# A transformer tower on one core: split opening loads, a reordered hand-over, and a head's output copy on VectorE

## The edit

The opening's doubled loads become two DMAs of 64 partitions each, and their order is gamma, then the second batch's `x`, then the wide weights. The layer norm's scale and offset of the variance move from two GpSimd operations to one on VectorE. GpSimd's four bias additions move behind the first two heads' maxima. The hand-over's order is rewritten on TensorE, VectorE and ScalarE. A head's output copy moves from ScalarE to VectorE (except the last), and its block 0 of value products from step 2 to step 3. The work put into the last heads comes one or two steps sooner, and the first turn of the logits moves into the last step. `turn_hn` writes to bank 5 in place of 7 for the first three batches, and a few waits follow from that.

```diff
@@ the loads at the start (SyncE)
-            def twice(of):
-                return of.rearrange("(o p) n -> o p n", o=1).to_broadcast([2, D, of.shape[1]])
+            def load_twice(to, of, done):
+                for j in range(2):
+                    sp.dma_start(to[D * j:D * (j + 1), :], of).then_inc(done, 16)
 ...
-            sp.dma_start(tok_w[:, :], twice(tok_pack)).then_inc(tok_w_loaded, 16)
+            load_twice(tok_w, tok_pack, tok_w_loaded)
             load_x(0)
 ...
+            for i in range(NT // 2):
                 sp.dma_start(gamma_sb[:, 2 * i:2 * i + 2, :], gamma_v[:, 2 * i:2 * i + 2, :]
                              ).then_inc(gamma_loaded[i], 16)
-            sp.dma_start(qkv_w[:, :], twice(aug_pack[0:D, :])).then_inc(aug_loaded, 16)
+            load_x(1)
+            sp.dma_start(wide_w[:, :], wide_pack).then_inc(wide_loaded, 16)
+            load_twice(qkv_w, aug_pack[0:D, :], aug_loaded)
 ...
@@ GpSimd
+                pool.wait_ge(vare_ready, n + 1)
+                gp.tensor_tensor(rstd[:, par, :], vare[:, par, :], half_pow[:, :], ALU.pow).then_inc(rstd_ready, 1)
+            for n in range(B):
+                power(n)
 ...
+            split_maxima(0, 0)
+            split_maxima(0, 1)
+            for b in range(B):
+                bias_residual(b)
+            with pool.Fori(1, G // 2 - 1) as g2:
                 for v in range(2):
+                    split_maxima(g2, v)
+            split_maxima(G // 2 - 1, 0)
 ...
             for b in range(B - 1):
                 scale_attention(b)
+            split_maxima(G // 2 - 1, 1)
@@ ScalarE
-                        if s == 1 and not (first and u == 0):
+                        if s == 1 and last and u == RING - 1:
                             output_copy(it, g, u)
@@ VectorE
+                dve.wait_ge(var_ready, n + 1)
+                V.tensor_scalar(vare[:, par, :], var[:, par, :], 1.0 / D if n < B else (1.0 + EPS) / D,
+                                EPS if n < B else EPS * EPS, ALU.mult, ALU.add).then_inc(vare_ready, 1)
 ...
+            def output_copy(it, g, u):
+
+                v = (u - 1) % RING
+                dve.wait_ge(pv_done[3], g * (NT // 4) + 1)
+
+                dve.wait_ge(o_stored[v % 2], it * 32 + 16 * (-1, 0, 0, 1)[u] + 1)
+                V.tensor_copy(o_t[:, v % 2, :], ps[:, PVB, 0:2 * P]).then_inc(o_copied[v], 1)
 ...
+                        if s == 1 and not (first and u == 0) and not (last and u == RING - 1):
+                            output_copy(it, g, u)
@@ TensorE
+            first_scores(0, 2)
             turn_y(B - 1)
-            first_scores(0, 2)
             turn_hn(B - 2)
-            first_scores(2, 3)
             project_qk(B - 2)
-            first_scores(3, 4)
+            first_scores(2, 4)
             project_vv(B - 2)
-            first_scores(4, 6)
             turn_hn(B - 1)
-            first_scores(6, 7)
+            first_scores(4, 5)
             project_qk(B - 1)
-            first_scores(7, 8)
+            first_scores(5, 6)
             project_vv(B - 1)
-            first_scores(8, 2 * NT)
+            first_scores(6, 2 * NT)
 ...
-            WITHIN = {(2, 2): [(project_attention, 0)], (2, 3): [(project_attention, 1)],
-                      (2, 5): [(project_attention, 2)], (3, 0): [(turn_norm, 0)], (3, 2): [(turn_norm, 1), (logits, 0)],
-                      (3, 5): [(turn_norm, 2), (logits, 1)], (3, 7): [(logits, 2)]}
+            WITHIN = {(2, 1): [(project_attention, 0)], (2, 2): [(project_attention, 1)],
+                      (2, 4): [(project_attention, 2)], (2, 6): [(turn_norm, 0)], (3, 1): [(turn_norm, 1), (logits, 0)],
+                      (3, 3): [(turn_norm, 2), (logits, 1)], (3, 5): [(logits, 2)], (3, 7): [(turn_logits, 0)]}
 ...
-                        if s > 1:
+                        if s == 3:
+                            values(it, g, 0, u)
+                        if s > 2:
                             values(it, g, s - 2, u)
```

More of the change, by code:

```diff
@@ L312, in proj_bank, with turn_bank @@
             return 2 if b < B - 1 else 7
+        def turn_bank(n):
+            return 7 if n == B - 1 else 5
         def up_bank(k):
@@ L553, in power, with bias_residual @@
                 par = n % 2
[L554 to L563, removed]
+                pool.wait_ge(vare_ready, n + 1)
+                gp.tensor_tensor(rstd[:, par, :], vare[:, par, :], half_pow[:, :], ALU.pow).then_inc(rstd_ready, 1)
+            for n in range(B):
+                power(n)
+            def bias_residual(b):
                 h_b = h_all[:, NT * b:NT * (b + 1), :]
@@ L568, in _ @@
                                  ALU.add).then_inc(h_biased, 1)
-            def split_maxima(g2):
-                for v in range(2):
[L573 to L590, removed]
@@ L592, in _, with split_maxima, step @@
-            split_maxima(0)
-            with pool.Fori(1, G // 2) as g2:
-                split_maxima(g2)
+            def split_maxima(g2, v):
+                g = g2 * 2 + v
+                pool.wait_ge(s1_reduced[0], g * (NT // 2) + NT // 2)
+                pool.wait_ge(s1_reduced[1], g * (NT // 2) + NT // 2)
+                pool.wait_ge(max_turned[v], g2 + 1)
+                k = g * 3
+                def step(n, ins):
+                    ins.then_inc(max_seq, 1)
+                    pool.wait_ge(max_seq, k + n)
+                p0, p1, p2 = (max_p[:, v, 0:PARTS * NT].rearrange("p (j i m) -> p j i m", j=2, i=PARTS)[:, :, i, :]
+                              for i in range(PARTS))
+                full, rest, zero = (m.rearrange("p (j c) -> p j c", j=2)
+                                    for m in (nmax[:, v, :], max_rest[:, v, :], zeros[:, :]))
+                step(1, gp.tensor_tensor(p0, full, zero, ALU.add))
+                step(2, gp.tensor_tensor(rest, full, p0, ALU.subtract))
+                step(3, gp.tensor_tensor(p1, rest, zero, ALU.add))
+                gp.tensor_tensor(p2, rest, p1, ALU.subtract).then_inc(max_split, 1)
@@ L655, in leave_hn @@
                 act.wait_ge(vv_done, n)
-                A.activation(hn_t[:, :], ps[:, 7, :], ACT.Copy).then_inc(hn_t_copied, 1)
+                A.activation(hn_t[:, :], ps[:, turn_bank(n), :], ACT.Copy).then_inc(hn_t_copied, 1)
             def high_part(n):
@@ L702, in _ @@
             leave_ret(B - 1)
+            leave_hn(B - 2)
+            high_part(B - 2)
             square(B - 1)
[L704 to L708, removed]
+            middle_part(B - 2)
+            leave_vv(B - 2)
+            leave_hn(B - 1)
+            high_part(B - 1)
+            middle_part(B - 1)
+            leave_vv(B - 1)
             def output_copy(it, g, u):
@@ L803, in _ @@
             V.memset(sq[:, :, :], 0.0).then_inc(warm_ready, 1)
-            dve.wait_ge(tok_w_loaded, 16)
+            dve.wait_ge(tok_w_loaded, 2 * 16)
             V.tensor_copy(bv_b[:, :], bv_c[0:D, :].to_broadcast([D, P])).then_inc(bv_spread, 1)
-            for m, value in ((half_pow, -0.5), (inv_d, 1.0 / D), (eps_s, EPS), (inv_d2, (1.0 + EPS) / D),
-                             (eps2_s, EPS * EPS), (zeros, 0.0)):
-                V.memset(m[:, :], value)
+            V.memset(half_pow[:, :], -0.5)
+            V.memset(zeros[:, :], 0.0)
             V.memset(qk_scale[0:D, :], SCALE)
@@ L1171, in _ @@
             warm(WARM[0])
[L1173 removed]
+            pe.wait_ge(tok_w_loaded, 2 * 16)
             pe.wait_ge(ident_ready, 1)
```

71 lines of the change are left out of this document (29 added, 42 removed).

## The program it belongs to

```
q, k, v = x Wq + bq, x Wk + bk, x Wv + bv
h  = prelu((gamma * (q k^T)) v Wo + bo)                  # 1: retention, one head, gamma is 1024 x 1024
h += softmax(scale q' k'^T + relative bias) v' Wp + bp   # 2: 8 heads of 8, per sequence: 32 heads in all
h += sum over the top 2 of 8 experts of weight * (gelu(xn W1[e] + b1[e]) W2[e] + b2[e])   # 3
```

## Baseline

| | |
|---|---|
| median of three runs | 622.64 us (620.24 to 628.53) |
| profiled execution, and its span | 624.25 us, 622.5 us |
| busy in the span: PE, DVE, ACT, POOL | 87%, 74%, 57%, 13% |
| granted TensorE clock, mean | 0.934 of full speed |
| opening to the first gate | 0 to 28.4 us |
| retention | 28.4 to 136.2 us |
| hand-over | 136.2 to 176 us |
| 32 heads | 176 to 518.6 us |
| routing and experts | 518.6 to 622.5 us |

### One profiled run, no edit

How to read it: one execution, slowest core, us unless ns; L and a number is a source line. 1 busy time by engine, 2 the same in 40 slices (tenths; PEclk the granted TensorE clock), 3 DMA queues, 4 the chain that set the end, 5 groups by cost and what they waited for, 6 DMA issues and landing times.

```text
span 622.5 us, 12955 instructions
## 1 busy us (share of the span) xinstructions
PE 541.1 (87%) x4240; PEld 176.9 (28%) x4240; DVE 460.4 (74%) x522; ACT 356.0 (57%) x627; POOL 80.9 (13%) x195
## 2 busy tenths in 40 slices
PE   4787989873589999999999999999999884999996
PEld 3313223221222223222223222223222431333221
DVE  2234656597699999999999999999999556465754
ACT  1100113112258888888888888888888663344452
POOL 9500020222001010101010101010100350020100
PEclk9995889895569999999999999999999988799999
DMA  6521005555423232323232323231334100000001
GB/s 170 165 82 55 10 0 174 160 164 146 109 87 83 68 84 68 84 66 83 65 86 63 88 61 90 58 93 55 94 86 118 35 9 28 20 0 18 17 1 33
DMA packets 50915, 46.33 MB, mean 74 GB/s; under 512 B 26085, under 2 KB 38854, under 8 KB 50886
## 3 DMA queue, kind: packets, MB, share of 16 engines
q1 hardware_dynamic: 50886, 45.94, 26.2%
HBM read 29.75 MB, written 16.17 MB: 74 GB/s over the span
## 4 chain that ended last, share of the span: by engine, by line
PE 57%; DVE 5%; ACT 4%; issue 4%; DMA 1%; SPq 1%; ACTq 0%; DVEq 0%
PE ps L1404 20%; PE ps L1389 13%; PE ps L1312 8%; PE ps L1537 5%; PE ps L1563 5%; ACT probs L728 4%; DVE nmax L862 2%; PE ps L1393 1%; PE ps L1419 1%; PE ps L1326 1%; PE ps L1550 1%; DVE probs L1136 1%; DMA maxima<-max_t 1%; PE ps L1444 1%; PE ps L1560 1%
## 5 line engine op out<-in xcount | busy, mean ns | idle before, releaser
L862 DVE TENSOR_REDUCE nmax<-ps 128x1 f32<-128x1024 f32 x256 | 301.5, 1218 | 23.1 <-PE ps L1312 17.4
L728 ACT ACTIVATE probs<-ps 128x512 f32<-128x512 f32 x512 | 277.8, 597 | 55.8 <-PE ps L1389 46.0
L1404 PE MATMUL ps<-probs,v_ring 128*32 128x256 f32 x2048 | 165.0, 394 | 0.0
L1312 PE MATMUL ps<-k_ring,q_ring 48*128 48x512 bf16 x512 | 104.2, 395 | 19.8 <-DVE nmax L862 19.8
L1389 PE MATMUL ps<-q_ring,k_ring 51*128 51x512 bf16 x512 | 102.9, 387 | 14.7 <-ACT probs L728 13.7
L1389 PEld LDWEIGHTS ps<-q_ring,k_ring 51*128 51x128 bf16 x512 | 30.6, 93 | 125.2 <-issue 84.9
L1404 PEld LDWEIGHTS ps<-probs,v_ring 128*32 128x32 f32 x2048 | 40.6, 108 | 87.9 <-ACT probs L728 48.5
L1136 DVE TENSOR_TENSOR probs<-probs,ps 128x1024 f32<-128x1024 f32 x32 | 39.1, 1221 | 29.9 <-PE ps L1550 26.8
L748 ACT ACTIVATE probs<-ps,wide_w 128x1024 f32<-128x1024 f32 x32 | 35.5, 1113 | 44.5 <-PE ps L1537 43.1
L882 DVE TENSOR_TENSOR gated<-ps,gamma_sb 128x1024 f32<-128x1024 f32 x32 | 38.7, 1219 | 21.7 <-PE ps L1230 17.6
L1241 PE MATMUL ps<-gated,v_s 128*64 128x512 f32 x128 | 39.0, 690 | 16.2 <-DVE gated L882 15.4
(11 more groups left out here) (163 smaller groups left out, 369.5 us busy)
## 6 DMA issues: line engine op xcount, KB each, us to landing
k_ring<-qk_parts SPq DMA_DIRECT2D x64, 96.0 KB, 2.4
q_ring<-qk_parts SPq DMA_DIRECT2D x64, 96.0 KB, 2.4
gamma_sb<-gamma_t SPq DMA_DIRECT2D x4, 1024.0 KB, 20.5
v_padded<-v_pad SPq DMA_DIRECT2D x4, 1024.0 KB, 4.8
v_ring<-v_padded SPq DMA_DIRECT2D x32, 128.0 KB, 3.2
outputs<-o_t SPq DMA_DIRECT2D x32, 128.0 KB
qk_parts<-qk_h SPq DMA_DIRECT2D x8, 384.0 KB, 4.4
x_ring<-bias_parts SPq DMA_DIRECT2D x32, 96.0 KB, 3.0
```

The source lines that it names most:

```text
L728: A.activation(probs[:, s % 4, HALF * j:HALF * (j + 1)], ps[:, key_bank(s, j), :], ACT.Exp).then_inc(exp_done[j], 1)
L862: V.tensor_reduce(nmax[:, par, s:s + 1], ps[:, bank:bank + 2, :].rearrange("p a n -> p (a n)"), AX, ALU.max, negate=True).then_inc(s1_redu ...
L1312: return mm(ps[:, bank + j, :], q_ring[rows, u, P * s:P * (s + 1)], k_ring[rows, u, HALF * j:HALF * (j + 1)], start=True, stop=(s > 0 or j ...
L1404: last = mm(ps[VC * j:VC * (j + 1), PVB, 0:2 * P], v_ring[:, u, m, :], probs[:, m % 4, 2 * P * j:2 * P * (j + 1)], start=(m == 0), stop=(m ...
```

## Expected

Slow doubled loads, waits and half clock bound the start, VectorE's waits the hand-over, a nearly full TensorE the heads. 624.25 - 9.0 - 6.7 - 6.0 - 3.9 - 6.7 + 3.1 - 1.0 = 594.0 us, range 583 to 607.

## Measured

Faster: a run takes 5.8% less time than it did.

The changed kernel takes **588.62 us** (median of 10 runs, 585.06 to 591.19) beside 624.2 us of the kernel before on the same chip (10 runs, 619.89 to 628.63): ratio 0.942, 95% interval 0.938 to 0.946. The forecast was 594.0, its range 583 to 607. The profiled execution took 590.29 us with a span of 588.5; before, 624.25 and 622.5.

| place in the trace | before | after | this part gives | forecast |
|---|---|---|---|---|
| first `project_k` starts | 19.42 | 10.21 | -9.2 | -9.0 |
| small tables start | 46.36 | 27.96 | -9.2 | -6.7 |
| first value product of the second batch | 63.43 | 39.76 | -5.3 | -6.0 |
| end of the retention | 136.20 | 105.27 | -7.3 | -3.9 |
| last of the first maxima ends | 177.61 | 138.73 | -7.9 | -6.7 |

What follows compares the result with a forecast made beforehand.

Steps and rivals of the forecast that it cites:

- Opening: Loads before the first key projection: split loads land sooner, projection starts near 9.65, or 13.2 without early copy; -9.0 us.
- The rival that the split is worth nothing: Split loads are no faster, so the gains up to the first batch's clock go: 616 us; chance 6%.
- First batch: First projection to small tables: VectorE's waits for gamma and the tables' inputs go; -6.7 us, lower end 3.3.
- Its clock: Behind the first batch's small tables: TensorE's 4.53 us wait shrinks, clock stays at 2.4 GHz; -6.0 us, ends 0 and 6.6.
- the rival of a low clock: Clock stays low after the small tables, so 6.0 us are lost: 600 us; chance 20%.
- Ends of the batches: Two later batches: GpSimd's bias addition moves away from VectorE's scaled norm, slow value products recover; -3.9 us.
- Hand-over: Retention to attention: VectorE has 28.6 us of work and 6.3 of waits in the new order; -6.7 us, ends 3 and 8.
- Heads: 28 attention heads: copy on VectorE, empty step 2 and two-block step 3 cost 0.11 us a head; +3.1 us.
- the double step: Step 3 of a head, with two blocks of value products: 1.15 + 0.57 = 1.72 us.
- VectorE did not become the bound: Rival: VectorE's idle 0.75 us a head stays, heads take 10.72, 12 us over 28 heads: 603 us; chance 15%.
- The slower rival: TensorE stands in step 3 of every head for the output copy, 54 us: 648 us; chance 2%.
- Last heads: First turn of the logits moves before the last value products, the routing with it; -1.0 us, ends +1 and -3.

## Looking back

### Why the forecast held, and which steps missed

*Opening.* The step held. The first projection starts at 10.21, between the 9.65 of the sum and the 13.2 without the copy's early start, and by the mechanism named. The rival that the split is worth nothing fell with the 22 us of its undoing. The Trainium skill's SBUF — State Buffer, section "Can I just issue two DMAs to hit both halves?", says that two such half loads together gain some 6% over one of them; no run here times a half load alone, and the runs show only that the two together beat one doubled load. The Trainium skill's DMA: Bandwidth & Descriptors, section "Why a DMA increments its semaphore by 16 and not by 1", says that the number of engines is the largest up to 16 that divides both sides' slowest dimension, which is two for a leading 2. The trace agrees: the row shows 0.13, and two of 16 are 0.125.

*First batch.* It gave 9.2 us, where 6.7 were forecast. The wait for gamma went as forecast: from the first gate to the tables the gain is 7.0. The rest is a term that was not in the sum. TensorE's first products run at half pace (1.97 us for what later takes 1.08). The first at full pace stand 10.3 us behind the first projection before (29.75) and 3.9 us behind it now (14.12), and between the projection and the first gate this gave 2.2 us (6.75 instead of 8.96). The order of the loads, which the forecast's reasoning leant on, is worth 1.6 us at the tables and nothing that the time shows.

*Its clock.* The step held: the clock stays up, and the rival of a low clock fell; with the split undone the wait and the half clock are both back. The row gives 5.3 us for 6.0, but the old stretch at half clock ran past the end of that row. The first step of the second batch took 3.58 us before (63.43 to 67.01) and takes 2.06 now (39.76 to 41.82), so another 1.5 us of this term stand in the next row: 6.8 in all, a little above its upper end of 6.6.

*Ends of the batches.* The mechanism held and the size did not: the rest of the retention gave 7.3 us for 3.9. Of this, 1.5 belong to the clock term above. TensorE's two waits at the ends of the batches became 3.2 us shorter (2.11 and 2.03 before, 0.49 and 0.40 now). The collision is 2.1 of that (107.37 - 105.27). The other 1.1 came with the variance's scaling on VectorE, for which the sum counted nothing: from the variance to the scaled norm it takes 2.05 us, where it took 2.40, and three other waits of TensorE became 0.2 longer each, which takes 0.6 back; no run undoes this step alone. The two half-clock stretches of 3.4 us each that began at 87 and 114 went, and the products up to the next waits became 1.5 and 1.6 us faster, where 0.9 each was counted. The additions cost nothing in the first head, with 1.21 us a maximum beside them. The Trainium skill's SBUF — State Buffer, section "Who interferes with whom", says that a VectorE instruction with at most one SBUF input does not contend with GpSimd; the trace agrees with these 1.21 us.

*Hand-over.* The step held, with 7.9 us for 6.7. The waits named measured 0.46 for the first score, 1.75 for the power, 1.73 for `qk_h` and 1.21 for the split of the maxima, where 0.3, 1.8, 1.7 and 1.1 were forecast.

*Heads.* The sign of the steady head was wrong: it became 0.07 us shorter (2 us in all) and not 0.11 longer. The mis-sized term is the double step, set at 1.72 and measured at 1.54: a second block behind a first costs 0.37 to 0.43, not 0.57. VectorE did not become the bound, though it is busy 97.33 of 102.00 us in these heads. What brought this row near its forecast is another miss, and so luck: the first head, to which no term was given, takes 3.1 us longer (15.1 for 12.0 from its step 0 to that of the next). The slower rival, TensorE standing for the copy, exists where the blocks are not moved (0.60 in step 2). There it makes a head 0.32 us longer than the changed one, 9 us over 28 heads and not 54.

*Last heads.* The step failed: from the last two heads to the end 3.3 us were lost, where 1.0 was to be gained. The turn of the logits did move (the routing's weights follow the last product 2.0 us sooner). The loss of 6.3 us in the last two heads goes with 17.1 us of half clock instead of 3.4: half of the additional 13.7 is 6.8, an estimate from the two rows of the clock. Why the clock fell is open.

The total came out near the forecast in part by luck: what was missed ahead (6.6 us more gained) and behind (2.8 us more lost) were of opposite sign.

### What to carry to other kernels

Look at the DMA share of each load alone: a transfer that uses 0.13 of the engines is one to be cut differently, and here the order of the loads hardly mattered once that was done. Two edits that free each other (a copy's engine and the step that waits for it) must be priced together, as each alone can be a loss (0.25 and 0.41 a head here). Price a second block of work in a step by its own increment, and give every stretch at half clock a term of its own.

### What the runs showed of the chip

- The clock column reads 1.00 in the opening while products take 1.97 us instead of 1.08 (12.21 and 31.60 above, with the windows from 2.00 to 26.00).
- The clock can fall, for 17.1 us, behind 6.4 us that were as busy (5.88) as in a run in which it held.
- With the first head's code unchanged, its stretch at half clock ended 7 to 14 us behind the first exponential from kernel to kernel.
